# Attention pooling of user behaviours on eight cores: the second layer's last eight units gathered over four chunks, masks loaded on 48 rows, and one tile's last pooling shared out

### What does this kernel compute?

```python
# q (2048, 128), x = behaviours (2048, 200, 128), masks (2048, 200) of 0 and 1; H1 = 80, H2 = 40
q = broadcast(queries[:, None, :])
feats = concatenate([q, x, q - x, q * x], axis=-1)
h = sigmoid(feats @ w1 + b1)          # 80 units
h = sigmoid(h @ w2 + b2)              # 40 units
scores = h @ w3 + b3                  # one score per behaviour
scores = where(masks != 0, scores, NEG_LARGE)
attn = softmax(scores, axis=1)        # over the 200 behaviours
out = sum(attn * x, axis=1)           # (2048, 128)
```

### Which lines change?

Units 32 to 39 are no longer computed for a couple of chunks at once. For each user position j of a chunk, four zero-padded copies of their weights (`w2_rest`) put the 8 units at rows 0, 8, 16 or 24 of quadrant j, according to the chunk's place in its group, and eight matmuls a couple over 200 columns add into one PSUM region; a group's four chunks thus share one 128x200 tanh (`rest_tanh`) in place of two of 128x400. The constant unit is gone: the constant that it carried is added to the mask's penalty, in a second VectorE instruction for each piece of masks. The exponentials move from PSUM to SBUF. The masks are stored as 48 rows in place of 128, loaded by four transfers a piece into a buffer that VectorE zeroes first, and two of the three pieces are issued one chunk later and two chunks earlier. In bursts 28, 29 and 30, the two users of tile 3 are taken from VectorE: ScalarE copies their spread weights to SBUF, GpSimd multiplies by the behaviours, ScalarE sums.

```diff
 MASK_AT_STEP = (5, 20, 44)
-MASK_AFTER = (5, 10, 16)
+MASK_AFTER = (6, 10, 14)
 PARTS = 3
 PART_ROWS = CHUNK
+USED_ROWS = PARTS * PART_ROWS
 PIECES = ((0, 32), (32, 32), (64, 16))
 REST = H2 - TILE
-W2_COLS = H2 + 1
+W2_COLS = H2
 ONE_BIAS = 20.0
-ONE_WEIGHT = 1000.0
 PENALTY = 2.0 ** 96
...
 BURSTS = USERS // BURST
+HELPED = (28, 29, 30)
+HELPED_TILE = TILES - 1
+def pooled_by_vector(bursts):
+    return BURST * bursts - PAIR * sum(q < bursts for q in HELPED)
 def users_of(burst, tile):
     g, pair = divmod(burst, CHUNK // PAIR)
     return [(g * BATCH + tile) * CHUNK + PAIR * pair + m for m in range(PAIR)]
-def second_at(step):
-    couple, part = divmod(step - 2, 2)
+def main_at(step):
+    couple, left = divmod(step - 2, 2)
+    return couple if left == 0 and 0 <= couple <= LAST_COUPLE else None
+def rest_at(step):
     if step == CHUNKS:
-        return [(couple, 0), (couple, 1)]
-    return [(couple, part)] if 2 <= step < CHUNKS else []
+        return LAST_COUPLE
+    couple, left = divmod(step - 3, 2)
+    return couple if left == 0 and 0 <= couple < LAST_COUPLE else None
 def scores_at(step):
...
         t1 = sb("t1", [128, T1BUF, CHUNK, L])
-        t2 = sb("t2", [128, 2, 2, BATCH, L])
+        t2 = sb("t2", [128, 2, BATCH, L])
+        t2_rest = sb("t2_rest", [128, 2, L])
+        e = sb("e", [128, L])
         masked = sb("masked", [128, L])
...
         pooled_sb = sb("pooled_sb", [128, USERS])
+        copied = sb("copied", [128, 2, PAIR * L])
+        product = sb("product", [128, 2, PAIR, L])
         bank = [ctx.enter_context(nc.psum_tensor(f"bank{i}", [128, 512], fp32)) for i in range(8)]
         z1_ps, z2_ps, wide_ps, score_ps = bank[0:2], bank[2], bank[3:7], bank[7][:, 0:L]
         const_ps, far_ps = bank[4], bank[5]
-        def z2_of(couple, m):
-            return z1_ps[m] if couple == LAST_COUPLE else z2_ps
+        def z2_of(couple):
+            return z1_ps[0] if couple == LAST_COUPLE else z2_ps
         def wide_of(q):
             return (z1_ps[1], z2_ps, z1_ps[0], bank[7]) if q == BURSTS - 1 else wide_ps
-        e = bank[7][:, L:2 * L]
+        rest_ps = bank[7][:, L:2 * L]
...
                 first, end = MASK_PIECES[p]
-                sp.dma_start(valid_i[:, first:end, :].rearrange("p g l -> p (g l)"),
-                             masks[:, first * L:end * L]).then_inc(in_mask[p], 16)
+                sp.wait_ge(mask_zeroed, p + 1)
+                for c in range(TILES):
+                    sp.dma_start(valid_i[TILE * c:TILE * c + USED_ROWS, first:end, :].rearrange("p g l -> p (g l)"),
+                                 masks[USED_ROWS * c:USED_ROWS * (c + 1), first * L:end * L]).then_inc(in_mask[p], 16)
             for i in range(CHUNKS):
...
             most = USERS - BLOCK
-            sp.wait_ge(pooled, most)
+            sp.wait_ge(pooled, pooled_by_vector(most // BURST))
+            sp.wait_ge(summed, PAIR * sum(q < most // BURST for q in HELPED))
             sp.dma_start(outT[:, 0:most], pooled_sb[:, 0:most]).then_inc(stored, 16)
-            sp.wait_ge(pooled, USERS)
+            sp.wait_ge(pooled, pooled_by_vector(BURSTS))
+            sp.wait_ge(summed, PAIR * len(HELPED))
             sp.dma_start(outT[:, most:USERS], pooled_sb[:, most:USERS]).then_inc(stored, 16)
...
                                         ALU.add).then_inc(wx_ready, 1)
+            def multiply(n):
+                first = users_of(HELPED[n], HELPED_TILE)[0]
+                pool.wait_ge(copy_done, n + 1)
+                if n >= 2:
+                    pool.wait_ge(summed, PAIR * (n - 1))
+                nc.gpsimd.tensor_tensor(product[:, n % 2, :, :].rearrange("p m l -> p (m l)"),
+                                        xs[:, (first // CHUNK) % XBUF, first % CHUNK:first % CHUNK + PAIR, :].rearrange("p m l -> p (m l)"),
+                                        copied[:, n % 2, :], ALU.mult).then_inc(product_done, 1)
             for g in range((CHUNKS - 1 - SPLIT_LAG) // BATCH + 1, GROUPS):
                 split_weights(g)
+                if g == GROUPS - 2:
+                    multiply(0)
+            for n in range(1, len(HELPED)):
+                multiply(n)
         @block.scalar
...
             act.wait_ge(bias1_set, CHUNK)
-            def second_tanh(couple, m):
+            def main_tanh(couple):
                 g, at = divmod(2 * couple, BATCH)
-                act.wait_ge(z2_mm, 2 * couple + m + 1)
-                if at == 0 and m == 0 and g >= 2:
+                act.wait_ge(z2_mm, couple + 1)
+                if at == 0 and g >= 2:
                     act.wait_ge(score_mm, g - 1)
-                nc.scalar.activation(t2[:, g % 2, m, at:at + 2, :].rearrange("p a l -> p (a l)"), z2_of(couple, m)[:, 0:2 * L], ACT.Tanh,
+                nc.scalar.activation(t2[:, g % 2, at:at + 2, :].rearrange("p a l -> p (a l)"), z2_of(couple)[:, 0:2 * L], ACT.Tanh,
                                      scale=0.25).then_inc(t2_done, 1)
+            def rest_tanh(g):
+                act.wait_ge(rest_mm, 2 * (g + 1))
+                if g >= 2:
+                    act.wait_ge(score_mm, g - 1)
+                nc.scalar.activation(t2_rest[:, g % 2, :], rest_ps, ACT.Tanh, scale=0.25).then_inc(t2_rest_done, 1)
             def exponentials(g):
...
                                      accum_out=e_sum[:, :]).then_inc(e_done, 1)
+            def sum_pair(n):
+                act.wait_ge(wide_mm, HELPED[n] + 1)
+                nc.scalar.activation(copied[:, n % 2, :], wide_of(HELPED[n])[HELPED_TILE][:, 0:PAIR * L], ACT.Copy).then_inc(copy_done, 1)
+                act.wait_ge(product_done, n + 1)
+                for m, u in enumerate(users_of(HELPED[n], HELPED_TILE)):
+                    nc.scalar.activation(product[:, n % 2, m, :], product[:, n % 2, m, :], ACT.Copy, accum_out=pooled_sb[:, u:u + 1]).then_inc(summed, 1)
             for i in range(STEPS):
...
                         if n == 0 and i >= T1BUF:
-                            act.wait_ge(z2_mm, 2 * ((i - T1BUF) // 2 + 1))
+                            act.wait_ge(rest_mm, (i - T1BUF) // 2 + 1)
                         for m in range(PAIR):
                             j = PAIR * n + m
                             last = nc.scalar.activation(t1[:, i % T1BUF, j, :], z1_ps[n][:, m * L:(m + 1) * L],
                                                         ACT.Tanh, bias=bias1[:, j, i:i + 1], scale=0.5)
                         last.then_inc(t1_done, 1)
-                for couple, m in second_at(i):
-                    second_tanh(couple, m)
+                couple = main_at(i)
+                if couple is not None:
+                    main_tanh(couple)
+                couple = rest_at(i)
+                if couple is not None and couple % 2:
+                    rest_tanh(couple // 2)
                 if "x" in PLAN[i]:
                     exponentials(counted(i, "x"))
+            for n in range(len(HELPED)):
+                sum_pair(n)
         @block.vector
...
                                                ALU.mult, ALU.add).then_inc(w2_set, 1)
+            nc.vector.memset(w2_rest[:, :, :, :], 0.0).then_inc(w2_zeroed, 1)
+            dve.wait_ge(w2_zeroed, 1)
+            dve.wait_ge(w2_set, CHUNK)
+            for c in range(BATCH):
+                nc.vector.tensor_copy(w2_rest[:, :, c, REST * c:REST * (c + 1)], w2_all[:, :, TILE:H2]).then_inc(w2_rest_set, 1)
             def last_constants():
                 dve.wait_ge(in_later, 16)
                 dve.wait_ge(shift_mm, 1)
-                nc.vector.tensor_tensor(w3_shifted[:, :], const_ps[:, 2 * TILE:2 * TILE + 1], w3_rest, ALU.add).then_inc(w3_shift_set, 1)
-                dve.wait_ge(w3_shift_set, 1)
+                nc.vector.tensor_copy(shift[:, :], const_ps[:, 2 * TILE:2 * TILE + 1]).then_inc(shift_set, 1)
                 nc.vector.tensor_scalar(w3_pick[:, 0, :], pick[:, 0, :], w3_main, None, ALU.mult).then_inc(w3_set, 1)
-                nc.vector.tensor_scalar(w3_pick[:, 1, :], pick[:, 1, :], w3_shifted[:, :], None, ALU.mult).then_inc(w3_set, 1)
+                nc.vector.tensor_scalar(w3_pick[:, 1:, :], pick[:, 1:, :], w3_rest, None, ALU.mult).then_inc(w3_set, 1)
                 nc.vector.tensor_copy(user_sel[:, :, :],
...
                                             b1_cols[j], 0.5, ALU.add, ALU.mult).then_inc(far_set, 1)
+            for first, end in MASK_PIECES:
+                nc.vector.memset(valid_i[:, first:end, :], 0).then_inc(mask_zeroed, 1)
             def set_penalty(p):
                 first, end = MASK_PIECES[p]
-                dve.wait_ge(in_mask[p], 16)
+                dve.wait_ge(in_mask[p], 16 * TILES)
                 nc.vector.tensor_scalar(penalty[:, first:end, :], valid_i[:, first:end, :], 0, PENALTY,
-                                        ALU.is_equal, ALU.mult).then_inc(penalty_set, 1)
+                                        ALU.is_equal, ALU.mult).then_inc(unshifted, 1)
+                dve.wait_ge(unshifted, p + 1)
```

(98 more changed lines are left out.)

### What did one profiled run look like?

The page is one execution under the profiler, slowest core; times in us unless marked ns, Lnnn a source line. Parts: engine busy times, 40 slices in busy tenths (PEclk is TensorE's granted clock), DMA queues, the critical chain, the costliest instruction groups (busy, mean ns, idle before and its releaser), DMA issues.

```text
span 160.9 us, 6940 instructions; the slowest of 8 cores (159.7 to 160.9 us)
## 1 busy us (share of the span) xinstructions
PE 142.8 (89%) x2664; PEld 82.8 (51%) x2664; DVE 107.0 (66%) x624; ACT 124.5 (77%) x354; POOL 121.0 (75%) x162
## 2 busy tenths in 40 slices
PE   7589969999999999999999999999999999996020
PEld 3267645656555556555555555565555565541010
DVE  6611530686867867676767676978677676767985
ACT  3179759898989888889889898989898888894000
POOL 1999739869797999898988989899989898502300
PEclk9999999999999999999999999999999999999955
DMA  5999998689876777787867767677667771000000
GB/s 126 216 295 317 319 319 240 192 258 294 222 205 196 196 168 208 183 204 198 205 200 191 192 185 198 177 204 208 200 193 193 198 199 39 4 8 0 0 31 2
DMA packets 10401, 28.90 MB, mean 180 GB/s; under 512 B 1280, under 2 KB 1792, under 8 KB 10368
## 3 DMA queue, kind: packets, MB, share of 16 engines
q1 hardware_dynamic: 10368, 28.46, 63.9%
HBM read 28.33 MB, written 0.13 MB: 177 GB/s over the span
## 4 chain that ended last, share of the span: by engine, by line
PE 83%; DVE 7%; DMA 5%; issue 2%; ACT 1%; SPq 1%; ACTq 0%; DVEq 0%
PE bank L474 42%; PE bank L492 29%; PE bank L507 7%; DVE xs L432 6%; PE bank L524 5%; DMA xs<-in_xT 5%; ACT t L347 1%; SPq L247 1%; PE bank L533 0%; ACT bank L331 0%; ACT t L322 0%; DVE part L419 0%; SPq L257 0%; DVE rest L424 0%; SPq L238 0%
## 5 line engine op out<-in xcount | busy, mean ns | idle before, releaser
L347 ACT ACTIVATE t<-bank,bias 128x200 f32<-128x200 f32 x256 | 88.6, 429 | 11.6 <-PE bank L474 7.7
L474 PE MATMUL bank<-xs,wx 128*32 128x200 f32 (+1 forms) x1536 | 83.1, 334 | 4.2 <-DMA xs<-in_xT 1.9
L432 DVE SCALAR_TENSOR_TENSOR xs<-xs,bank 128x200 f32<-128x200 f32 x256 | 74.8, 357 | 16.7 <-PE bank L524 16.7
L474 PEld LDWEIGHTS bank<-xs,wx 128*32 128x32 f32 (+1 forms) x1536 | 53.8, 105 | 41.4 <-issue 26.8
L303 POOL TENSOR_TENSOR wx<-wx_raw,w_xbc 128x320 f32<-128x320 f32 x63 | 56.0, 888 | 5.8 <-PE bank L474 0.9
L492 PE MATMUL bank<-t,w_all 128*9 128x400 f32 (+1 forms) x512 | 57.3, 501 | 0.2 <-ACT t L347 0.2
L322 ACT ACTIVATE t<-bank 128x400 f32<-128x400 f32 x64 | 32.9, 513 | 10.5 <-PE bank L492 10.5
L293 POOL TENSOR_TENSOR wx_raw<-early_sb,later_sb 128x320 f32<-128x320 f32 x48 | 34.6, 721 | 0.0
L275 POOL TENSOR_SCALAR part<-rest,later_sb 128x200 bf16<-128x200 f32 x16 | 12.5, 783 | 21.6 <-DVE rest L424 21.5
L432 DVE DVE_READ_ACCUMULATOR xs<-xs,bank 128x1 f32 x256 | 21.0, 82 | 0.0
L492 PEld LDWEIGHTS bank<-t,w_all 128*9 128x9 f32 (+1 forms) x512 | 14.5, 99 | 7.6 <-issue 5.0
(11 more groups left out here) (35 smaller groups left out, 26.0 us busy)
## 6 DMA issues: line engine op xcount, KB each, us to landing
xs<-in_xT SPq DMA_DIRECT2D x64, 400.0 KB, 4.1
valid_i<-in_masks SPq DMA_DIRECT2D x2, 600.0 KB, 8.7
valid_i<-in_masks SPq DMA_DIRECT2D x1, 400.0 KB, 11.2
early_sb<-in_early SPq DMA_DIRECT2D x1, 194.0 KB, 2.6
later_sb<-in_later SPq DMA_DIRECT2D x1, 148.5 KB, 8.4
mid_sb<-in_mid SPq DMA_DIRECT2D x1, 120.0 KB, 6.2
out<-pooled_sb SPq DMA_DIRECT2D x1, 120.0 KB, 1.7
out<-pooled_sb SPq DMA_DIRECT2D x1, 8.0 KB, 1.5
```

What stands on the lines that cost most here:

```text
L347: last = nc.scalar.activation(t1[:, i % T1BUF, j, :], z1_ps[n][:, m * L:(m + 1) * L], ACT.Tanh, bias=bias1[:, j, i:i + 1], scale=0.5)
L432: nc.vector.scalar_tensor_tensor(x_of(u), x_of(u), 1.0, wide_of(q)[c][:, m * L:(m + 1) * L], ALU.mult, ALU.mult, accum_out=pooled_sb[:, u: ...
L474: last = nc.tensor.matmul(z1_ps[n][at:at + units, m * L:(m + 1) * L], wx[:, i % WBUF, j, h:h + units], x_of(i * CHUNK + j), start=True, st ...
```

### What were the times without the change?

| What | Value |
|---|---|
| Time, median of 3 runs | 163.39 us (163.22 to 163.84) |
| The profiled execution: its own time, and its span | 162.73 us, 160.9 us (core 5) |
| TensorE matmuls | 142.8 us busy, 89% |
| ScalarE | 124.5 us busy, 77% |
| GpSimd | 121.0 us busy, 75% |
| VectorE | 107.0 us busy, 66% |
| ScalarE, tanh of 128x400 (L322) | 64 times, 513 ns, 32.9 us |
| ScalarE, tanh of 128x200 (L347) | 256 times, 429 ns, 88.6 us |
| ScalarE, four tanhs of 128x200 in a row, at 143.31 us of the chain | 1.28 us |
| GpSimd, 128x320 product and sum (L293, L303) | 721 ns and 888 ns |
| GpSimd, the two steps of a split (L275, L280) | 783 ns and 572 ns |
| VectorE, one user pooled (L432) | 357 ns, and 82 ns for its accumulator |
| Mask loads | 400, 600 and 600 KB |
| All loads | 28.33 MB; a chunk 400 KB; 321 GB/s from 20 to 24 us |

### What was predicted before the run?

The prediction took TensorE to set the pace in the middle and a chain ended by VectorE to bound the end. Savings of 0.2 + 1.7 + 0.3 = 2.2 us gave 161.2 us, range 159.6 to 162.5.

### Faster or slower?

The kernel now needs 1.0% more time.

| What | Before | After |
|---|---|---|
| Time, median | 163.65 us (7 runs) | 165.28 us (7 runs, 164.67 to 166.03) |
| Ratio of the two, 95% interval | | 1.0103 (1.0078 to 1.0127) |
| Profiled execution: time, span | 162.73, 160.9 us | 164.67, 162.9 us (core 7) |
| Start to ScalarE's first tanh of step 16 | 41.9 us | 43.0 us |
| Step 16 to step 60 | 94.05 us | 96.0 us |

The change made the kernel slower, by 1.0%. The last four rows come from the start times of ScalarE's first-layer tanhs (four a step) in the profiled executions, each a median or, for the first, a mean of the eight cores. The three later stretches agree to 0.3 us over the cores. The first does not: it is 41.3 to 42.5 us before and 41.2 to 44.3 after, and the slowest core sets the time.

The account below looks back on a forecast made before the run.

Parts of the forecast that it names:

- The tail: End of the kernel, a chain that VectorE ends: shorter last tanh saves 0.2 us, six users leaving VectorE save 1.7 us.
- if the helpers keep up: Condition on the 1.7 us: the helpers' multiplies and sums, about 1.1 us each, end in the same microsecond as VectorE.
- ScalarE's saved tanhs are off the path: Tanh work removed from ScalarE, some 0.6 us a group, about 10 us in all, was taken to gain 0.
- The middle costs nothing: Middle, paced by TensorE: the gathered units leave its work as it was, 16 narrow instructions 0.68 us against 0.67; 0 counted.
- The head gains 0.3 us: Seventh step, TensorE still for 1.55 us: smaller masks could remove some, zeroing and four issues cost it again; 0.3 us saved.
- The prediction's strongest way to the other side: Mask transfers wait for VectorE's zeroing, next chunks late, GpSimd ends behind VectorE: together 164.5 us; chance of slower 0.04.

### Why was the prediction wrong?

The forecast was 161.2 us, 2.2 us faster; the kernel took 165.28, and 1.0% more than before. The main cause is that parts of the change which I priced at nothing or, at the head, as a gain of 0.3 us, cost TensorE, the engine that sets the pace, about 3.6 us: 1.6 at the head and 2.0 in the middle. They ate the tail's 1.95 and more. In the middle the cost came through VectorE, whose work on the exponentials and penalties got longer (0.95 and 0.85 us); at the head TensorE, with more instructions for the same work, ran out of loaded instructions at an earlier point of its work (narrow matmuls alone, in the kernel before, cost 1.2 us there).

**The tail: right.** After the last chunk VectorE ends the chain. The prediction took 1.7 us for six users that VectorE hands over in the last bursts and 0.2 for the shorter last tanh, if the helpers keep up. From the first tanh of step 63 to the end the kernel went from 17.7 to 15.75 us on every core. With the helpers alone put into the kernel before, that stretch took 16.0 us and the kernel 160.59 against 162.81 us: this part of the change by itself makes the kernel 1.2% faster.

**ScalarE's saved tanhs are off the path: right.** ScalarE's busy time in a stretch of 20 us fell from 18.10 to 16.20 us and nothing got faster.

**The middle costs nothing: wrong, by 1.95 us.** The prediction looked at TensorE's own instructions, and there it was nearly right: the narrow matmuls alone, in the kernel before, took 0.15 us more over 44 steps. What it left out is what the gathering forces elsewhere. The exponentials leave PSUM for SBUF, and the constant that a 41st unit had carried becomes a second pass over the penalties. I took VectorE, at 14 us of 20, for an engine with time to spare. But the split and the burst behind it lie between the exponential and the moment when TensorE may write the banks again, and there the room was some tenths of a microsecond.

- With only the exponentials in SBUF the kernel before took 95.0 us for steps 16 to 60 in place of 94.05, and 0.8% more in all. The first split instruction rose from 487 to 755 ns in the mean. It takes 385 ns alone and up to 1,100, mostly about 1,000, when GpSimd works beside it; the second takes 427 ns or 919 to 1,019. The SBUF page of the Trainium skill, "SBUF — State Buffer", section "SBUF: two separate sides", says that VectorE and GpSimd share a pair of ports under an exclusive lock, taken by VectorE's instructions in a two-port mode or, against a GpSimd instruction that reads SBUF, with two SBUF inputs. By that rule, the trace agrees: both instructions were steady at 487 and 426 ns with their input in PSUM, GpSimd beside them or not, and once it is in SBUF both take longer only where an instruction of GpSimd overlaps them.
- With only the second penalty instruction left out of the change the same steps took 95.15 us in place of 96.0. That instruction over 1,200 columns runs 1.34 us between two bursts, and GpSimd's sum beside it took 1.40 us in place of 0.88.

0.95, 0.85 and 0.15 us, each from two kernels that differ in that part alone, add up to the 1.95 that are missing. Group by group of four steps the sum is less clean. From step 16 to 24 the changed kernel takes 8.60 us a group, where the narrow matmuls alone take 8.56 and the kernel before and the one with exponentials in SBUF 8.55; from step 28 on that last one and the changed kernel both take 8.65. So the gathered units' own cost may be up to 0.05 us a group, 0.5 in all, in part hidden behind the split's; that was not tried apart.

**The head gains 0.3 us: wrong, it lost about 1.6.** The prediction saw TensorE stand for 1.55 us in chunk 7, took it for a wait for data while the transfers ran at full rate, and hoped that smaller masks would shorten it. But the trace names no transfer of data there: the idle time is "issue", in the middle of matmuls that wait for nothing. TensorE was out of instructions. The stall comes behind its 683rd or 684th matmul or weight load in every kernel, others of the kind stand a multiple of 250 earlier or later, and each ends 0.95 to 1.7 us after a piece of 16 KB of instructions has landed. This piece passes between the loads of behaviours, which in the kernel before have the transfer engines fully busy from 20 to 24 us (share 1.00).

As the count is fixed, with more instructions for the same work TensorE is less far when it stands still. In the kernel before it had done half of the first layer of chunk 7, and ScalarE had tanhs to do meanwhile; in the changed kernel it was two matmuls short of the end of the second layer ahead of it. In the profiled executions the first tanhs of steps 6 and 8 lie 4.98 us apart before and 5.60 after, as a mean of the cores; two cores of the changed kernel, whose piece had landed by 17.7 us, took 4.53.

With nothing but narrow matmuls in the kernel before, the mean core came to step 16 at 42.85 us in place of 41.7, with 6.16 us between those two tanhs, and the kernel took 1.07% more. With nothing but 16 tiny idle matmuls at the very start, 32 instructions in time that was idle, it came there at 42.35 and the kernel took 0.38% more (0.05 to 0.72), although no work at all was added behind them. The granted clock is no rival here: three cores of eight in either kernel have a stretch at 1.2 GHz past 9 us of the head, and by step 6 the mean cores are 0.13 us apart.

**The queue that waits for the zeroing.** The prediction's strongest way to the other side was that the mask transfers wait for VectorE's zeroing on the one queue, the next chunks come late and GpSimd ends behind VectorE, with 164.5 us. The first half happened: the queue stood from 7.4 to 13.2 us (median of the cores) and chunk 7 was issued at 14.8 us in place of 9.8. Zeroing the first piece earlier, in the changed kernel, brought chunk 7 back and the ratio from 1.0103 to 1.0069, with intervals that overlap; the mean core still came to step 16 1.0 us later than in the kernel before beside it, and in its trace steps 6 to 8 took 6.02 us, not 4.98. So the queue may be a part of the head's loss, and its share of the time is not settled. GpSimd kept up: VectorE still ends the chain.

**What stays open.** Why TensorE goes on only 0.95 to 1.7 us after the piece has landed, why the piece is not fetched earlier, and how the head's 1.6 us split between instructions and queue: narrow matmuls alone cost the mean core 1.2 us, the changed kernel with its queue freed lost 1.0, and for the rest the queue is a candidate, not shown. A fetch that starts early, as in two cores of the changed kernel (15.6 and 16.75 us, with no stall at that place), occurred only in the two kernels whose queue stood still; the two effects may then partly cancel, and that was not tried apart.

### What carries over to other kernels?

When a part of a kernel is moved, price what the move forces on others, above all an operand that goes from PSUM to SBUF for an engine which works beside GpSimd: follow it to the next wait of the busiest engine, as a low busy share does not mean room at that point. Idle time marked "issue" in a row of matmuls that wait for nothing, in a stretch where the loads fill the transfer engines, was here a shortage of instructions: count the matmuls and weight loads ahead of it, and look at when the pieces of instructions land. Instructions added ahead of such a point cost time, even ones that ran in idle time. And when a change has parts that do not need each other, try them apart: here one part was worth 1.2%, and the whole lost 1.0%.

### What did the hardware show that I had not expected?

- The same VectorE instruction over 128x200 took 487 ns from PSUM, 385 ns from SBUF with GpSimd idle, and about 1,000 ns from SBUF beside a GpSimd instruction of 0.88 us. GpSimd's sum stretched from 0.88 to 1.40 us beside VectorE's pass over 1,200 columns.
- TensorE's instructions arrive in pieces of 16 KB, about 256 instructions (21 pieces for 5,328 matmuls and weight loads, 23 for 5,840). At the border of one it stood for up to 2.0 us, always within the first 44 us, and never in the middle, where the transfer engines are some 60 to 76% busy (before, 20 to 24 us: 100%). These stops lay 250 matmuls and weight loads apart.
